# Token means and variances of a K/V projection summed on chip from the transposed activations, in place of rows read twice and means sent through memory

## The chip, the cores and the metric

The kernel runs on all 8 cores of one Trainium2 chip. Each core works alone: nothing is exchanged, and each computes the output of its own 1024 tokens. The metric is the device time of the slowest core in microseconds (us), as the median over runs.

## What is computed

One transformer block over 8192 tokens of width 2048: a linear-attention layer with a layer norm ahead of it, then a mixture-of-experts layer. This change touches the first half:

```python
xn = (x - mean(x)) / sqrt(var(x) + 1e-5)           # per token
q = relu(xn @ Wq); k = relu(xn @ Wk); v = xn @ Wv  # 32 heads of 64
kv = einsum('bhsd,bhse->bhde', k, v); ks = k.sum(s) # over all 8192 tokens
out = (q @ kv) / clip(q @ ks, 1e-6)
x = x + out @ Wo + bo
# then x + MoE(layernorm(x)): 8 experts, top 2, silu(x w1 + b1) w2 + b2
```

`kv` and `ks` are sums over all tokens, so every core projects K and V of all 8192 tokens, and Q and the rest of its own 1024 only.

## The kernel before

**Tiling.** Tokens go in 64 tiles `n` of 128; four tiles are a group `g` (16 groups, NG). The first 8 tiles are the core's own. Wk and Wv (bf16, 16 MB together) stay in SBUF as 8 column blocks `c` of 512: even `c` is K, odd `c` is V. The K/V stage is 512 items (NI): item `i` is group `i // 32`, block `(i // 4) % 8`, tile `i % 4` of the group; 16 matmuls (line 865) fill bank 6 or 7 of PSUM in turn, and ScalarE evicts it (lines 776 and 779), scaled by `rstd` of the token where x was only centred. After the first item of each second block `kv_products` (line 849, 16 matmuls) adds K^T V and the key sums of the two blocks before into banks 0 to 5.

**Input of an item.** TensorE wants x transposed, `xc_slot(n)` (bf16, 8 tiles deep). The host gives x twice: `xr` by rows and `xt` transposed, 1 MB a tile each in f32. SyncE's queue (SP) brings both in half tiles `r` of 512 KB, each through three slots. VectorE (DVE) does, group by group: `stats_group(g)`, bn_stats over the rows of four tiles (lines 520, 521, 524), the variance to ScalarE for the square root (line 761) and a reciprocal (line 528); then `sub_group(g)`, which subtracts the mean from the transposed pieces (line 552). There a token is a column, so its mean has to stand in every partition: SP writes the 512 means of the group to memory (`meand`, line 340), waits for them, and reads them back broadcast to all partitions (line 351). For the first two groups `rstd` takes the same way (lines 343, 354), the own tiles are normalized in full (lines 549, 550), and they are written to `xnt` for the Q projection later on.

**What sets the order.** All queues are written out by hand with semaphores. SP takes in order: 8 row pieces of a group, 3 transposed pieces, means out, means in, 5 transposed pieces. GpSimd (POOL) first loads Wk and Wv with a cast from f32 to bf16 (8 loads, 2 MB each as written), then from item 32 on, one each 7.5 items of line 865 (`pace()`, the last at item 444), issues 56 casts from memory to memory (Wq, Wo and the experts' w1, w2; lines 434 to 449). All of these run on the same 16 DMA engines as SP's loads.

**After the stage**, unchanged but for two places: Q projection (line 886), attention (898, 901), output projection (926), layer norm, routing, 23 blocks of expert work (1007, 1034).

## Time and profile before

| | us |
|---|---|
| median of 3 runs (2 others 3132.53 and 3156.7) | 3136.45 |
| the profiled execution, slowest core | 3147.04 |
| span of its slowest core (core 4) in the profile | 3145.5 |
| spans of its 8 cores | 3062.6 to 3145.5 |
| TensorE busy on core 4 | 2619.7 (83%) |
| VectorE, ScalarE busy | 638.8 (20%), 516.1 (16%) |
| HBM read, written by core 4 | 719.10 MB, 150.04 MB |

The profile is of one execution, taken on its slowest core; times in its rows count from the span's start. PE is TensorE, ACT ScalarE. "PEclk" is TensorE's granted clock, 1.00 being 2.4 GHz. A matmul's own time in a row (383 ns) overlaps with its neighbours; their pitch is read from runs of many of them. Rows on DMA give the size written, and the time from issue to landing.

### The profile page before, as it was taken

What the parts mean: (1) busy time and instruction counts of PE and PEld (TensorE: products, weight loads), DVE (VectorE), ACT (ScalarE), POOL (GpSimd) and SP (SyncE); (2) the same over time, 40 slices, a digit from 0 to 9 for tenths busy, and PEclk for the clock granted to TensorE, in tenths of its full rate; (3) what the DMA queues carried; (4) which work ended last, traced back from release to release, by engine and by line L of the source; (5) the groups of instructions that cost most, each with busy time, mean ns of one, the idle gap of its engine ahead of it and who ended that gap; (6) DMA issues with size and microseconds to landing.
All of it is one profiled execution on the core that took longest, in us unless ns stands there. A gap on an engine that the chain in (4) does not pass through costs nothing.

```text
span 3145.5 us, 33422 instructions; the slowest of 8 cores (3062.6 to 3145.5 us)
## 1 busy us (share of the span) xinstructions
PE 2619.7 (83%) x13329; PEld 1240.7 (39%) x13329; DVE 638.8 (20%) x1036; ACT 516.1 (16%) x698; POOL 313.6 (10%) x303
## 2 busy tenths in 40 slices
PE   0088979878969969979979889999999577877898
PEld 0034434333434434434434334444444333443444
DVE  1032020201211112012020202210235422222222
ACT  0011111111111111111111111111342111111111
POOL 1000000000000000000000000000102033333343
PEclk9999989989989989989989999999999798988999
DMA  9756989989979779897888988514223667878730
GB/s 174 118 140 109 123 142 109 157 96 132 158 113 148 117 114 156 122 144 135 114 138 98 164 105 129 151 37 159 96 102 133 211 195 225 268 177 249 217 109 1
DMA packets 111464, 439.07 MB, mean 140 GB/s; under 512 B 52336, under 2 KB 52608, under 8 KB 96464
## 3 DMA queue, kind: packets, MB, share of 16 engines
q0 software_dynamic: 36144, 238.11, 46.1%
q1 hardware_dynamic: 75168, 198.82, 26.1%
q8 instruction: 109, 1.79, 0.3%
q14 instruction: 43, 0.35, 0.1%
HBM read 719.10 MB, written 150.04 MB: 276 GB/s over the span
## 4 chain that ended last, share of the span: by engine, by line
PE 48%; DMA 42%; another core or an unknown queue 4%; DVE 4%; issue 2%; ACT 0%; SPq 0%; POOL 0%; DVEq 0%; POOLq 0%; ACTq 0%
PE PS L865 26%; DMA RM<-xr 14%; DMA RM<-xt 9%; DMA RX<-xn,RB 7%; PE PS L1034 7%; DMA RB<-meand 6%; PE PS L1007 5%; DMA meand<-mv 4%; PE PS L926 4%; PE PS L886 4%; DMA rstdd<-rstd 1%; DVE RX L552 1%; PE PS L990 1%; PE PS L849 1%
## 5 line engine op out<-in xcount | busy, mean ns | idle before, releaser
L865 PE MATMUL PS<-RW,RX 128*128 128x512 bf16 x8192 | 1806.3, 383 | 368.2 <-DVE RX L550 171.0
L865 PEld LDWEIGHTS PS<-RW,RX 128*128 128x128 bf16 x8192 | 803.5, 99 | 1343.3 <-issue 410.2
L552 DVE TENSOR_TENSOR RX<-RM,RB 128x1024 bf16<-128x1024 f32 x112 | 134.6, 1223 | 919.4 <-DMA RB<-meand 470.3
L776 ACT ACTIVATE RM<-PS,rstd 128x512 bf16<-128x512 f32 x224 | 153.9, 687 | 794.6 <-PE PS L865 794.6
L1007 PE MATMUL PS<-RW,RX 128*128 128x512 bf16 (+1 forms) x1104 | 244.6, 381 | 18.6 <-DMA RW<-w1b,RB 17.5
L779 ACT ACTIVATE RM<-PS,rstd 128x512 bf16<-128x512 f32 x224 | 153.6, 687 | 603.7 <-PE PS L865 603.7
L520 DVE BATCH_NORM_STATS2 st<-RM 128x6 f32<-128x512 f32 x128 | 88.8, 694 | 542.0 <-DMA RM<-xr 538.6
L1034 PE MATMUL PS<-RW,RM 128*128 128x512 bf16 x736 | 176.8, 396 | 3.4 <-DMA RW<-w2b,RB 3.4
L1007 PEld LDWEIGHTS PS<-RW,RX 128*128 128x128 bf16 x1104 | 111.2, 103 | 141.5 <-issue 45.5
L926 PE MATMUL PS<-RW,RX 128*128 128x512 bf16 x512 | 114.8, 383 | 0.0
L886 PE MATMUL PS<-RW 128*128 128x512 bf16 x512 | 113.0, 379 | 0.0
L1034 PEld LDWEIGHTS PS<-RW,RM 128*128 128x128 bf16 x736 | 73.0, 102 | 87.7 <-issue 17.8
L836 ACT ACTIVATE RM<-RM,RB 128x2048 f32<-128x2048 f32 x23 | 46.1, 2003 | 347.5 <-DVE RM L745 347.5
L445 POOL DMA_DIRECT2D w1b<-w x24 | 12.2, 509 | 774.4 <-PE PS L865 774.4
L521 DVE BATCH_NORM_STATS2 st<-RM 128x6 f32<-128x512 f32 x128 | 86.5, 676 | 0.0
L990 PE MATMUL PS<-cb,RX 128*128 128x128 bf16 x368 | 30.8, 250 | 64.7 <-DMA RX<-xn,RB 64.7
L718 DVE TENSOR_TENSOR RM<-PS,RM 128x512 f32<-128x512 f32 (+1 forms) x69 | 44.0, 645 | 197.9 <-PE PS L1007 120.5
L745 DVE TENSOR_TENSOR RM<-PS,RM 128x512 f32<-128x512 f32 x92 | 57.1, 683 | 129.6 <-PE PS L1034 129.6
L449 POOL DMA_DIRECT2D w2b<-w x24 | 12.2, 510 | 672.5 <-PE PS L865 672.5
L470 POOL DMA_INDIRECT RW<-w1b,RB x66 | 66.5, 1007 | 123.2 <-PE PS L1007 89.3
L886 PEld LDWEIGHTS PS<-RW 128*128 128x128 bf16 x512 | 50.1, 98 | 60.2
L926 PEld LDWEIGHTS PS<-RW,RX 128*128 128x128 bf16 x512 | 49.8, 99 | 59.3 <-issue 3.5
(132 smaller groups left out, 992.0 us busy)
## 6 DMA issues: line engine op xcount, KB each, us to landing
RM<-xr SPq DMA_DIRECT2D x128, 512.0 KB, 12.7
RM<-xt SPq DMA_DIRECT2D x128, 512.0 KB, 15.6
w1b<-w POOLq DMA_DIRECT2D x16, 2048.0 KB, 25.0
w2b<-w POOLq DMA_DIRECT2D x16, 2048.0 KB, 26.1
w1b<-w POOLq DMA_DIRECT2D x8, 1536.0 KB, 23.0
w2b<-w POOLq DMA_DIRECT2D x8, 1536.0 KB, 20.3
RW<-wk POOLq DMA_DIRECT2D x4, 2048.0 KB, 65.0
RW<-wv POOLq DMA_DIRECT2D x4, 2048.0 KB, 78.0
```

The lines of the kernel that those rows point to most:

```text
L470: E.indirect_dma_start(out=dst, out_offset=None, in_=table, in_offset=bass.IndirectOffsetOnAxis(ap=ix[:, b:b + 1], axis=0), bounds_check=b ...
L520: E.bn_stats(st[:, 12 * h:12 * h + 6], row_slot(r)[:, 0:512])
L521: E.bn_stats(st[:, 12 * h + 6:12 * h + 12], row_slot(r)[:, 512:1024]).then_inc(stats_done, 1)
L552: E.tensor_tensor(dst, src, mean, ALU.subtract).then_inc(sub_done, 1)
L776: E.activation(k_slot(q, t), bank(6 + i % 2), AF.Relu, scale=scale).then_inc(proj_evac, 1)
L779: E.activation(v_slot(q, t).rearrange("p (a k) -> p a k", k=130)[:, :, 0:128], bank(6 + i % 2).rearrange("p (a k) -> p a k", k=128), AF.Id ...
L865: ins = E.matmul(bank(6 + i % 2), xc_slot(n)[:, 128 * dt:128 * dt + 128], wspace(c)[:, 512 * dt:512 * dt + 512], start=(dt == 0), stop=(dt ...
L886: ins = E.matmul(bank(o + c), wq_pair(p)[:, 128 * dt:128 * dt + 128], xnT(dt)[:, 512 * c:512 * c + 512], start=(dt == 0), stop=(dt == NDT ...
L926: ins = E.matmul(bank(bk), attnT(p)[:, 128 * t:128 * t + 128], wo_pair(p)[:, 512 * c:512 * c + 512], start=(p == 0), stop=(p == NPAIR - 1))
L990: ins = E.transpose(bank16(h)[:, 128 * u:128 * u + 128], xg(b)[:, d0:d0 + 128], ident)
L1007: ins = E.matmul(bank(c, z - a), xTb(b)[:, 128 * dt:128 * dt + 128], w1p[c][:, (z - a) * dt:(z - a) * dt + z - a], start=(dt == 0), stop=( ...
L1034: ins = E.matmul(bank(4 + c), hT[:, 128 * ht:128 * ht + 128], w2p[g][:, 2048 * (ht - h0) + 512 * c: 2048 * (ht - h0) + 512 * c + 512], sta ...
```

## The change

`xr` is now read for the core's own 1024 tokens only, in the residual later on. Means and variances come from the transposed tile, a whole tile of 1 MB at a time through two slots (`xt_slot(n)`, half of `RM` that rows and pieces held). For tile n, DVE sums the tile's 16 blocks to 128 x 128 (`sum_x`, a reduce over a view with a stride of 128 elements), splits that into three bf16 parts (`in_parts`), and TensorE multiplies a matrix of ones with them, which leaves the token sums in every partition (`sums`); ScalarE scales them into `mean_bc(n)`; DVE subtracts in place; ScalarE copies the result to `xc_slot(n)` in two halves (`centred`) and squares the slot in place in two halves (`squared`); DVE reduces the squares, splits them, and TensorE sums these into a column, from which ScalarE takes `std` and DVE `rstd`. These sums use banks 6 and 7 in turn with the items; `sums_after` is the table that says after which item the mean of which tile and the variance of which are summed: one of each after every eighth item, and closer together ahead of and in group 0. ScalarE's copies and squares come 2, 3, 4 and 5 items behind.

The own tiles are now only centred; they go to memory as `xct`, and Q is left without its factor `rstd`, which falls out of the quotient; the clip's 1e-6 becomes a row of thresholds `thr` per token, from three more small matmuls.

```diff
+    def xt_slot(n):
+        return RM[:, 2048 * (n % 2):2048 * (n % 2) + 2048]
+
+    def mean_bc(n):
+        return RM[:, 4096 + 128 * (n % 2):4096 + 128 * (n % 2) + 128]
+
...
+    thr = RB[:, 0:1024]
...
+        return RW[:, 0:16384].rearrange("p (t k) -> p t k", t=NTT)[
+            :, 4 * c:4 * c + 4, 128 * dt:128 * dt + 128]
...
+
+    sums_before = [(0, None), (1, 0)]
+    sums_after = {0: (2, 1), 1: (3, 2), 2: (None, 3),
+                  5: (4, None), 11: (5, 4), 18: (6, 5), 24: (7, 6)}
+    for g in range(1, NG):
+        for j in range(4):
+            n = 4 * (g + 1) + j
+            if n <= NKT:
+                sums_after[32 * g + 8 * j] = (n if n < NKT else None, n - 1)
+    sums_at = sorted(sums_after)
...
+        for n in range(NKT):
+            if n >= 2:
+                if n - 2 < NTT:
+                    E.wait_ge(xc_rdy, 2 * (n - 2) + 2)
+                    E.dma_start(out=xct[n - 2], in_=xc_slot(n - 2)).then_inc(xct_out, 16)
+                E.wait_ge(sq_red, n - 1)
+            E.dma_start(out=xt_slot(n), in_=xt[n]).then_inc(xt_in[n % 2], 16)
...
+        def in_parts(total, part, rdy):
+
+            step(E.tensor_copy(part(0), total))
+            step(E.tensor_sub(total, total, part(0)))
+            step(E.tensor_copy(part(1), total))
+            step(E.tensor_sub(total, total, part(1)))
+            E.tensor_copy(part(2), total).then_inc(rdy, 1)
+
+        def sum_x(n):
+            E.wait_ge(xt_in[n % 2], 16 * (n // 2 + 1))
+            step(E.reduce_sum(xsum, xt_slot(n).rearrange("p (dt k) -> p k dt", dt=NDT), axis=AX.X))
+            in_parts(xsum, xpart, xpart_rdy)
 
         E.wait_ge(const_in, 16 * 4)
...
+        sum_x(0)
+        for n in range(NKT):
+            if n >= 1:
+                E.wait_ge(bank_evac, std_use[n - 1])
+                E.reciprocal(rstd[:, n - 1:n], std[:, n - 1:n]).then_inc(rstd_rdy, 1)
+            E.wait_ge(bank_evac, mean_use[n])
+            xv = xt_slot(n).rearrange("p (dt k) -> p dt k", dt=NDT)
+            E.tensor_tensor(xv, xv, mean_bc(n).unsqueeze(1).to_broadcast([128, NDT, 128]),
+                            ALU.subtract).then_inc(sub_done, 1)
+            if n + 1 < NKT:
+                sum_x(n + 1)
+            E.wait_ge(sq_done, 2 * n + 2)
+            ins = E.reduce_sum(qsum, xt_slot(n).rearrange("p (dt k) -> p k dt", dt=NDT), axis=AX.X)
+            ins.then_inc(sq_red, 1)
+            E.wait_ge(sq_red, n + 1)
+            in_parts(qsum, qpart, qpart_rdy)
+        E.wait_ge(bank_evac, std_use[NKT - 1])
+        E.reciprocal(rstd[:, NKT - 1:NKT], std[:, NKT - 1:NKT]).then_inc(rstd_rdy, 1)
 
         E.wait_ge(kv_mm, 4 * NG)
...
+        def sums_out(m, v):
+            bk = 6 + uses[0] % 2
+            uses[0] += 1
+            E.wait_ge(sum_mm, sums[0] + 1)
+            sums[0] += 1
+            if m is not None:
+                ins = E.activation(mean_bc(m), bank(bk, 128), AF.Copy, scale=1.0 / D)
+            if v is not None:
+                ins = E.activation(std[:, v:v + 1], bank(bk)[:, 128:129], AF.Sqrt, bias=eps_c,
+                                   scale=1.0 / D)
+                if v < NTT:
+                    ins = E.activation(thr[:, 128 * v:128 * v + 128], bank(bk)[:, 256:384],
+                                       AF.Sqrt, bias=teps_c, scale=1e-12 / D)
+            ins.then_inc(bank_evac, 1)
+
...
+        def centred(n, h):
+            if h == 0:
+                E.wait_ge(sub_done, n + 1)
+                if n == NTT:
+                    E.wait_ge(xct_out, 16 * NTT)
+            E.copy(xc_slot(n)[:, 1024 * h:1024 * h + 1024],
+                   xt_slot(n)[:, 1024 * h:1024 * h + 1024]).then_inc(xc_rdy, 1)
+
+        def squared(n, h):
+            E.wait_ge(xc_rdy, 2 * n + 2)
+            sl = xt_slot(n)[:, 1024 * h:1024 * h + 1024]
+            E.activation(sl, sl, AF.Square).then_inc(sq_done, 1)
...
+            bk = 6 + uses[0] % 2
+            uses[0] += 1
+            if c == 0:
+                E.wait_ge(rstd_rdy, n + 1)
             E.wait_ge(proj_mm, i + 1)
             if q >= 2:
                 E.wait_ge(kv_mm, q - 1)
-            scale = 1.0 if g < 2 else rstd[:, n:n + 1]
...
+                             bank(bk).rearrange("p (a k) -> p a k", k=128), AF.Identity,
+                             scale=rstd[:, n:n + 1]).then_inc(bank_evac, 1)
+            if i in sums_after:
+                m, v = sums_after[i]
+                sums_out(m, v)
+                if m is not None and i < 4:
+                    for h in range(2):
+                        centred(m, h)
+                    for h in range(2):
+                        squared(m, h)
+            for d, part in ((2, centred), (3, centred), (4, squared), (5, squared)):
+                m = sums_after[i - d][0] if i - d >= 4 and i - d in sums_after else None
+                if m is not None:
...
+        def sums(m, v):
+            bk = 6 + uses[0] % 2
+            if uses[0] >= 2:
+                E.wait_ge(bank_evac, uses[0] - 1)
+            uses[0] += 1
+            if m is not None:
+                E.wait_ge(xpart_rdy, m + 1)
+                for k in range(3):
+                    ins = E.matmul(bank(bk, 128), ones, xpart(k), start=(k == 0), stop=(k == 2),
+                                   skip_group_check=True)
+            if v is not None:
+                E.wait_ge(qpart_rdy, v + 1)
+                for k in range(3):
+                    ins = E.matmul(bank(bk)[:, 128:129], qpart(k), ones[:, 0:1],
+                                   start=(m is None and k == 0), stop=(k == 2),
+                                   skip_group_check=True)
+                if v < NTT:
+                    for k in range(3):
+                        ins = E.matmul(bank(bk)[:, 256:384], ones, qpart(k), start=False,
+                                       stop=(k == 2), skip_group_check=True)
+            ins.then_inc(sum_mm, 1)
+
+        for m, v in sums_before:
+            sums(m, v)
...
             if c == 0:
-                E.wait_ge(sub_done, 2 * n + 2)
+                E.wait_ge(xc_rdy, 2 * n + 2)
             if g == 0 and t == 0:
                 E.wait_ge(w_in[c], 16)
-            if i >= 2:
-                E.wait_ge(proj_evac, i - 1)
+            bk = 6 + uses[0] % 2
+            if uses[0] >= 2:
+                E.wait_ge(bank_evac, uses[0] - 1)
+            uses[0] += 1
             for dt in range(NDT):
-                ins = E.matmul(bank(6 + i % 2), xc_slot(n)[:, 128 * dt:128 * dt + 128],
+                ins = E.matmul(bank(bk), xc_slot(n)[:, 128 * dt:128 * dt + 128],
                                wspace(c)[:, 512 * dt:512 * dt + 512],
                                start=(dt == 0), stop=(dt == NDT - 1))
...
+            if i in sums_after:
+                m, v = sums_after[i]
+                sums(m, v)
```

The lines removed in the same places are those of `sync_program`, `stats_group`, `sub_group` and `root` above.

On SP, in a group of the middle of the stage, the queue before is this (`meand` the means in memory, `mv` the means in SBUF; brackets name the semaphores waited for):

```order
L351 DMA RB<-meand 128x512 [waits mean_out,sub_done]
L325 DMA RM<-xt 128x1024 [waits sub_done] x5
L332 DMA RM<-xr 128x1024 [waits stats_done] x8
L325 DMA RM<-xt 128x1024 [waits sub_done] x3
L340 DMA meand<-mv 128x4x1 [waits rstd_rdy]
L351 DMA RB<-meand 128x512 [waits mean_out,sub_done]
```

and in the kernel after, at the start:

```order
L354 DMA RM<-xt 128x2048 x2
L352 DMA xct<-RX 128x2048 [waits xc_rdy]
L354 DMA RM<-xt 128x2048 [waits sq_red]
L352 DMA xct<-RX 128x2048 [waits xc_rdy]
L354 DMA RM<-xt 128x2048 [waits sq_red]
```

and from tile 9 on to the end of the stage:

```order
L352 DMA xct<-RX 128x2048 [waits xc_rdy]
L354 DMA RM<-xt 128x2048 [waits sq_red] x55
L358 DMA RW<-xct 128x8x2048 [waits xct_out,proj_mm]
L363 DMA RW<-wqb 128x4x2048 [waits wq_cast,proj_mm]
```

What moved: rows, means out and means in are gone; each load of a whole tile waits for the reduction of the squares two tiles back (`sq_red`), and for the first 8 tiles a write of 512 KB (`xct`) goes ahead of it on the queue.

On VectorE, group 2 before: the last two operations of its statistics, its eight subtractions, and the first of the next group's statistics:

```order
L526 TENSOR_SCALAR ve<-mv 128x4
L528 RECIPROCAL rstd<-sd 128x4
L552 TENSOR_TENSOR RX<-RM,RB 128x1024 x8
L520 BN_STATS st<-RM 128x6
L521 BN_STATS st<-RM 128x6
L520 BN_STATS st<-RM 128x6
L521 BN_STATS st<-RM 128x6
```

and after, one tile in the middle of the stage (L525 the reciprocal of tile n - 1, L528 the subtraction of tile n, L516 the sum of tile n + 1, L508 to L512 its split, L533 the sum of the squares of tile n, with the first row of its split):

```order
L525 RECIPROCAL rstd<-std 128x1 [waits bank_evac]
L528 TENSOR_TENSOR RM<-RM 128x2048 [waits bank_evac]
L516 TENSOR_REDUCE RM<-RM 128x128 [waits xt_in0]
L508 CAST RM<-RM 128x128 [waits dve_self]
L509 TENSOR_TENSOR RM<-RM 128x128 [waits dve_self]
L510 CAST RM<-RM 128x128 [waits dve_self]
L511 TENSOR_TENSOR RM<-RM 128x128 [waits dve_self]
L512 CAST RM<-RM 128x128 [waits dve_self]
L533 TENSOR_REDUCE RM<-RM 128x128 [waits sq_done]
L508 CAST RM<-RM 128x128 [waits sq_red]
```

What moved: the sum of the next tile, with its wait for the load (`xt_in`), now stands ahead of the reduction of this tile's squares, and the load after next waits for that reduction.

On TensorE, after, around one row of the table (L915 the items, L871 `kv_products`, L887 and L892 the sums; before there is only L865 in the place of L915 and L849 in that of L871):

```order
L915 MATMUL PS<-RW,RX 128x512 [waits bank_evac]
L915 MATMUL PS<-RW,RX 128x512 x15
L871 MATMUL PS<-RM 128x129 [waits bank_evac]
L871 MATMUL PS<-RM 128x129 x15
L887 MATMUL PS<-RM,cb 128x128 [waits bank_evac,xpart_rdy]
L887 MATMUL PS<-RM,cb 128x128 x2
L892 MATMUL PS<-cb,RM 128x1 [waits qpart_rdy]
L892 MATMUL PS<-cb,RM 128x1 x2
L915 MATMUL PS<-RW,RX 128x512 [waits bank_evac]
```

What moved: six short matmuls stand between `kv_products` and the next item, with waits for both splits of DVE.

## Rows read from the trace of the kernel before

**Rows 1.** windows by stage: us, busy us (instructions) per engine, PEclk, DMA share, GB/s
```profile
168.00:301.00 133.00, 121.24 (x578) 55.11 (x579) 47.97 (x56) 19.09 (x33) 0.51 (x1) 0.97 0.58 131
301.00:2000.00 1699.00, 1510.59 (x7508) 705.20 (x7506) 275.93 (x390) 284.86 (x430) 27.96 (x55) 0.95 0.88 131
2000.00:2223.00 223.00, 223.00 (x1117) 104.66 (x1115) 18.48 (x25) 42.70 (x63) 0.00 (x0) 1.00 0.28 88
2223.00:3145.00 922.00, 764.88 (x4133) 375.72 (x4130) 279.76 (x539) 167.95 (x170) 275.34 (x231) 0.92 0.54 169
```

**Rows 2.** line 865 on PE: ns min/median/max, first and last start us
```profile
L865 PE MATMUL PS<-RW,RX x8192: 376/379/634, 168.3 to 2223.3; 128*128 128x512 bf16 x200
```

**Rows 3.** timeline of PE around the end of item 32: start us, us
```profile
273.26 27.79 PE L865 MATMUL PS<-RW,RX 128*128 128x512 bf16 x128
300.89 1.10 PE L849 MATMUL PS<-RM 128*128 128x129 bf16 x16
301.83 27.79 PE L865 MATMUL PS<-RW,RX 128*128 128x512 bf16 x128
```

**Rows 4.** waits: us in total, times, longest us
```profile
DVE st L520 <- DMA RM<-xr: 538.6, 79, 40.0
DVE RX L552 <- DMA RB<-meand: 470.3, 12, 80.9
...
DVE RX L552 <- DMA RM<-xt: 358.5, 59, 28.0
```

**Rows 5.** DMA queues and issues of 301 to 2000 us: KB each, us to landing
```profile
q0 software_dynamic: 4213, 108.70, 56.3%
q1 hardware_dynamic: 38731, 112.66, 31.6%
...
RM<-xr SPq DMA_DIRECT2D x104, 512.0 KB, 16.8
RM<-xt SPq DMA_DIRECT2D x104, 512.0 KB, 17.0
w1b<-w POOLq DMA_DIRECT2D x16, 2048.0 KB, 25.0
```

**Rows 6.** DMA queue of 2000 to 2200 us, mostly without casts
```profile
q1 hardware_dynamic: 4525, 18.60, 29.6%
```

**Rows 7.** chain that ended last, 100 to 170 us: start us, us, what
```profile
103.32 51.13 another core or an unknown queue
```

**Rows 8.** groups by line and shape: busy us, mean ns, idle before
```profile
L776 ACT ACTIVATE RM<-PS,rstd 128x512 bf16<-128x512 f32 x224 | 153.9, 687 | 794.6 <-PE PS L865 794.6
...
L552 DVE TENSOR_TENSOR RX<-RM,RB 128x1024 bf16<-128x1024 f32 x112 | 134.6, 1223 | 919.4 <-DMA RB<-meand 470.3 <-DMA RM<-xt 358.5 <-PE PS L865 90.3
...
L794 ACT ACTIVATE RM<-RM 128x1024 f32<-128x1024 f32 x16 | 16.9, 1057 | 20.4 <-DVE RM L575 20.4
...
L761 ACT ACTIVATE sd<-ve 128x4 f32<-128x4 f32 x16 | 3.2, 200 | 108.4 <-DVE ve L526 108.4
...
L761 ACT ACT_TABLE_LOAD x1 | 1.3, 1283 | 100.3 <-DVE ve L526 100.3
```

**Rows 9.** timeline of DVE in the first 103 us: start us, us, instruction
```profile
12.29 0.69 DVE L520 BATCH_NORM_STATS2 st<-RM 128x6 f32<-128x512 f32 x1 [0.27 <-DMA RM<-xr]
...
26.24 0.69 DVE L520 BATCH_NORM_STATS2 st<-RM 128x6 f32<-128x512 f32 x1 [12.30 <-DMA RM<-xr]
...
98.29 0.69 DVE L520 BATCH_NORM_STATS2 st<-RM 128x6 f32<-128x512 f32 x1 [12.24 <-DMA RM<-xr]
...
99.68 0.26 DVE L524 BATCH_NORM_AGGREGATE mv<-st 128x2 f32<-128x24 f32 x1
100.05 0.17 DVE L526 TENSOR_SCALAR ve<-mv 128x4 f32<-128x4 f32 x1
```

**Rows 10.** loads of xt, 160 to 2240 us
```profile
DMA to landing us min/median/max: 3.6/15.5/61.8
```

**Rows 11.** casts into w1b, 500 to 2000 us
```profile
DMA to landing us min/median/max: 16.4/24.4/33.8
```

193 lines of the change are left out of this document (58 added, 135 removed).

## Prediction

> **What bounds it now.** Read the windows by stage first [rows 1]. The last window, all that follows the K/V stage, takes 922 us and the change hardly touches it. In 2000 to 2223 us TensorE is never idle and holds a granted clock of 1.00; in 301 to 2000 us it is busy for 1510.6 of 1699 us with the DMA share at 0.88. So TensorE is the limit only where the casts have ended. Its line 865 starts at 168.3 us and ends at 2223.3 us [rows 2]. Undisturbed, 8 items take 27.63 us and the `kv_products` behind them 0.94 us [rows 3]: 3.454 us an item, 28.57 us a tile. In the window of 168 to 301 us stand 578 matmuls, which are 33 items of 16 and three times 16 of `kv_products`, so item 32 ends at 300.9 us [rows 1, 3]. The other 479 items need 479 x 3.454 + 60 x 0.94 = 1711 us; they took 2223.3 - 300.9 = 1922. That is 211 us of stalls, and before them 168 us in which TensorE had nothing.
>
> The waits say why [rows 4]: VectorE waited 538.6 us for rows, 470.3 us for means on their way back from memory, 358.5 us for transposed pieces. The DMA rows say why these are slow [rows 5]: the casts take 56.3% of the 16 engines and SP's queue 31.6%. Where the casts are gone, 18.60 MB took 29.6% of 200 us, 3.2 us a MB [rows 6]; beside them a piece of 512 KB lands after 16.8 or 17.0 us [rows 5]. It is the turn beside a cast that costs, not the bytes. At the start two small writes of means and rstd needed 51.13 us, behind weights and pieces [rows 7].
>
> **Taken away.** All loads of rows in the stage, both ways of the means, and with them half of SP's bytes: of 31.6% some 16% stay. With that the four-tile step goes too, in which all means of a group had to be there before its first subtraction.
>
> **Added on TensorE.** Six short matmuls a tile in the steady part. `kv_products` makes 16 in 0.94 us, 59 ns each [rows 3]: 0.35 us. The item behind waits for its bank's eviction, 0.69 us [rows 8], which lies under the 0.94 + 0.35 us of other work. A tile then takes 28.92 us. 57 such places after item 32: +20 us; with the clock unchanged.
>
> **Added on ScalarE.** Four pieces of 1024 columns a tile at 1.06 us and two short ones at 0.2 to 0.3 us, beside 8 evictions at 0.69 [rows 8]: 10.3 of 28.9 us. No two of the long ones share an item, and 0.69 + 1.06 is under 3.45, so no eviction is late. Square may or may not need a table of its own; two loads of 1.28 us a tile [rows 8] would still fit.
>
> **Added on VectorE.** Subtraction 2 x 1.22 = 2.45 us [rows 8]. Each split is five dependent operations; two such in a row start 0.37 us apart [rows 9], at 128 columns I take 0.4, so 2.0 us. The two reductions of 2048 elements, with a stride of 512 bytes, have no row here. The nearest is line 552, 1.19 ns an element [rows 8]: R = 2.45 us. I take that, keep 4.9 for the range, and see no reason for less. Together some 11.5 of 28.9 us.
>
> **The chain of a tile.** Let T be the end of the sums on TensorE. ScalarE has the mean at T+0.8, VectorE has subtracted at T+3.5 and summed the next tile at T+7.9, if it is there. ScalarE's second square stands behind the eviction of the fifth item after: 5 x 3.454 + 0.7 + 1.06 = T+19.1. Squares reduced at T+21.6, split at T+23.6. The next sums are at T+28.9: slack 5.3 us. All of this lies beside the items.
>
> **The load.** Load n+2 is issued at T+21.6. VectorE takes it ahead of the next reduction of squares, so it must be there 4.45 us before the next T+19.1: within 22.0 us of its issue nothing moves, up to 27.3 us the slack takes it, once. Loads run one at a time: a tile cannot take less than L + 4.45 + 2.45 = L + 6.9 us. What is L for 1 MB? Beside casts the median of the pieces is 15.5 us, with up to three in the queue [rows 10]; a cast lands after 16.4 to 33.8, median 24.4 us [rows 11], and one is issued each 7.5 items, 26.8 us. A load that comes with a new cast shares turns with all of it, one that comes late waits a few us: I take 5 to 28 us, mean 16. The mean is well under 22. But the phase of load against cast moves only 1.8 us a tile, so bad ones come in a row: 28, 26.2, 24.4, 22.6 exceed 22 by 13 us together, 8 more than the slack, once in 15 tiles. Casts run beside 50 tiles: 27 us; for long casts (33.8) and bursts (61.8 was seen) I add half of that. Stalls: 40 us where there were 211.
>
> **The start.** Beside the weight loads six pieces landed between 26.24 and 98.29 us, 14.4 us each, 8 rows of 4 KB for each DMA engine [rows 9]. Tile 0 is there at 12.3 us as now; tile 1 has as many turns as one piece: 26.7. From load 2 on an `xct` write goes ahead, so 28.8 us and 1 for the issue. Sum of tile 1 at 31.2, squares of 0 at 33.6, load 2 at 63; 67.5 and 69.9; load 3 at 99; 103.4 and 105.9; load 4 at 135; 139.5, squares of tile 2 long done, those of tile 3 at 142, split at 144. Then TensorE may take item 3; the weights have come by then as fast as needed. From there the rows of the table are 3, 6, 7, 6 and 8 items apart; two of them come 2 us late, and the sums take 2 more: 30 items and 3 `kv_products` later item 32 ends at about 144 + 103.6 + 2.8 + 6 = 257 us, 44 less than 300.9.
>
> That tile 1 takes 14.4 us rests on shares by turns: its rows in memory are 8 KB, one to a turn. If shares went by bytes it would be 28.8: loads 1, 2 and 3 there at 41, 91 and 141 us, load 4 near 160 with the weights gone, item 3 at 170, 26 us later. The Trainium skill ("DMA: Bandwidth & Descriptors", Queues, rings and completion order) has turns: an engine goes round its queues at the grain of a packet. By it the start stays as summed; the pieces in the rows are all of one size and can't tell the two apart, so both ends stay in the range.
>
> **Sum.** Against the profile's own 3147.0 (span 3145.5 and 1.5 around it): 3147 - 44 - 211 + 20 + 40 = 2952. The median of the runs lies 10.6 lower than the profiled one; part of that is luck in stalls that vanish, so I take 4 off: **2948 us**. Own range 2885 to 3015: the start 28 better (turns of 1.3 us where 1.8 were seen, over 56 turns) or 26 worse, stalls 5 to 85.
>
> **Rivals.**
> *Reductions at half speed* (R = 4.9): slack 2.9, a tile at least L + 11.8, so the limit for L is 17.1; 28 down in steps of 1.8 exceeds it by 38 us in 15 tiles, 3.3 times 35 = 117 in place of 27, with the start's eight reductions 20 more: about 3058.
> *Reductions far slower, slower than before.* For it: nothing on VectorE in this trace reads with such a stride. With R three times 2.45 the tile needs L + 16.7 = 32.7 us against 32.1 before (1922 us for 479 items), and the start's gain is gone: no change. Beyond it decides; at four times (9.8) the splits are ready at T+30.9 and the loop takes L + 21.6 = 37.6 us: 60 x 5.5 = 330 slower, about 3480. Against: neither line 552 nor the others show a rate that hangs on layout.
> The Trainium skill ("SBUF — State Buffer", The DMA port swizzle) speaks for this rival: it says that each access which crosses into a new line of 16 bytes pays, and here every element does. No row here shows it or denies it.
> *Loads longer than taken*, L at the median cast, 24.4, on average: 31.3 us a tile, 50 x 2.4 = 120 us in place of 40: 3030.
> *The stage was not bound by loads at all*: excluded, since TensorE without casts keeps its pace [rows 1].
>
> **Chances.** Forecast 0.66; half speed 0.14; longer loads 0.10; far slower 0.05 and no change 0.03; better than its range 0.02. Range 2885 to 3065, which takes in the first and the third rival and leaves out the other two. This kernel can be told from no change at about 1%: faster 0.92 (the forecast, what lies below it, and the two middle rivals), same 0.03, slower 0.05.
>
> **What would show it.** Reductions: mean of the TENSOR_REDUCE rows, 2.45. Start: first long run of line 915 near 144 us, item 32 ended near 257. Loop: landing of the loads, median near 16, TensorE's stalls 20 to 85 us, waiting for VectorE's splits when loads are long. Windows from 260 us on at a clock of 0.98 or more and a DMA share near 0.8. K/V stage ended near 2028, the rest 922 still. It is wrong if VectorE's idle time is gone, if ScalarE's evictions come late, or if the casts, now at TensorE's full pace, fill the engines.

## The result and the profile after

| | us |
|---|---|
| after: 2926.09, 2926.41, 2928.45; median | 2926.41 |
| before: 3132.53, 3136.45, 3156.7; median | 3136.45 |
| ratio after to before, 95% interval | 0.928 [0.923, 0.934] |
| the profiled execution of after; span of its slowest core, core 5 | 2926.09; 2924.4 |
| spans of its 8 cores | 2898.2 to 2924.4 |
| HBM read by that core (719.10 MB before) | 647.27 MB |

The change makes the kernel 7% faster. Left out here and below are executions in which one die ran at a much lower clock. First two lines of the page of after, core 5: busy time by engine, and the chain that ended last.

```profile
PE 2627.2 (90%) x13737; PEld 1258.3 (43%) x13737; DVE 1057.3 (36%) x1436; ACT 792.6 (27%) x1074; POOL 313.2 (11%) x303
...
PE 81%; DMA 13%; DVE 3%; issue 1%; ACT 1%; POOL 0%; DVEq 0%; SPq 0%; POOLq 0%; ACTq 0%
```

VectorE and ScalarE work more than before (1057 us for 639, 793 for 516), TensorE 7.5 us more; and yet the span is shorter, as TensorE now ends most of the chain. The windows by stage of after, core 5, with the columns of [rows 1] (us, busy us and instructions of PE, PEld, DVE, ACT, POOL, then PEclk, DMA share, GB/s):

```profile
0.00:160.00 160.00, 43.45 (x201) 19.43 (x202) 60.20 (x70) 27.39 (x41) 9.74 (x16) 0.77 0.83 160
160.00:260.00 100.00, 92.75 (x466) 43.31 (x465) 41.58 (x48) 32.33 (x48) 0.51 (x1) 0.93 0.23 69
260.00:1760.00 1500.00, 1499.26 (x7811) 713.04 (x7809) 634.14 (x728) 505.36 (x731) 27.93 (x55) 1.00 0.68 110
1760.00:2010.00 250.00, 249.01 (x1265) 117.33 (x1263) 52.35 (x66) 66.47 (x92) 1.63 (x1) 1.00 0.25 89
2010.00:2924.00 914.00, 742.71 (x4005) 365.19 (x4003) 269.04 (x525) 161.09 (x163) 273.37 (x231) 0.91 0.56 162
```

The third row is the finding: 1499.26 us busy of 1500, where [rows 1] had 1510.6 of 1699. Line 915, the items, answers to line 865 of [rows 2]:

```profile
L915 PE MATMUL PS<-RW,RX x8192: 376/379/634, 39.1 to 1984.1; 128*128 128x512 bf16 x200
```

The stage ends at 1984.1 us, not 2223.3. The timeline of TensorE in after, core 5, shows item 3 (135.57), the two late sums (line 892 with a wait), the end of item 32 (258.78) and the steady pace behind it; [rows 3] is its counterpart:

```profile
135.57 11.92 PE L915 MATMUL PS<-RW,RX 128*128 128x512 bf16 x48
...
174.16 0.22 PE L892 MATMUL PS<-cb,RM 128*128 128x1 bf16 x3 [3.77 <-DVE RM L512]
...
228.06 0.22 PE L892 MATMUL PS<-cb,RM 128*128 128x1 bf16 x3 [2.92 <-DVE RM L512]
...
258.78 1.10 PE L871 MATMUL PS<-RM 128*128 128x129 bf16 x16
...
260.13 27.79 PE L915 MATMUL PS<-RW,RX 128*128 128x512 bf16 x128
...
288.69 0.33 PE L887 MATMUL PS<-RM,cb 128*128 128x128 bf16 x3
288.86 0.22 PE L892 MATMUL PS<-cb,RM 128*128 128x1 bf16 x3
288.94 27.79 PE L915 MATMUL PS<-RW,RX 128*128 128x512 bf16 x128
```

From 260.13 to 288.94 is one tile: 28.81 us, for 28.57 before, so the six short matmuls cost 0.24 us: 0.17 for the three of 128 columns (line 887), 0.08 for the three of one column (line 892). The waits of after up to 2100 us (in total, times, longest), core 5:

```profile
DVE RM L533 <- ACT RM L765: 432.9, 50, 16.2
...
DVE RM L516 <- DMA RM<-xt: 304.7, 38, 19.1
...
PE PS L887 <- DVE RM L512: 75.5, 4, 23.1
...
PE PS L892 <- DVE RM L512: 47.6, 7, 25.9
```

VectorE waited 1367.4 us for transfers in three rows [rows 4] and waits 304.7 us for loads now. What is new are waits for ScalarE: 432.9 us for the squares, and 242.0 us for `std` in a row not shown. Next to nothing of it reaches TensorE after item 32: all but 0.6 us of its own two rows above lies in the first 230 us. The transfers of after from 260 to 1760 us, by queue (packets, MB, share of 16 engines), to be set beside [rows 5]:

```profile
q0 software_dynamic: 4208, 108.53, 57.9%
q1 hardware_dynamic: 7486, 54.52, 10.1%
```

And the landing of the loads of xt, 290 to 1800 us, and then of the casts into w1b, 300 to 2000 us (the counterparts of [rows 10] and [rows 11]):

```profile
DMA to landing us min/median/max: 4.8/10.9/23.3
...
DMA to landing us min/median/max: 14.3/20.9/23.5
```

A load of 1 MB now lands after 10.9 us in the median, where one of 512 KB took 15.5; a cast after 20.9, not 24.4. Last, the groups by line of after (busy us, mean ns, idle before):

```profile
L533 DVE TENSOR_REDUCE RM<-RM 128x128 f32<-128x2048 f32 x64 | 233.6, 3650 | 433.1 <-ACT RM L765 432.9
...
L516 DVE TENSOR_REDUCE RM<-RM 128x128 f32<-128x2048 f32 x64 | 233.8, 3654 | 304.7 <-DMA RM<-xt 304.7
...
L528 DVE TENSOR_TENSOR RM<-RM 128x2048 f32<-128x2048 f32 x64 | 146.7, 2292 | 14.9 <-ACT RM L745 14.3
```

A reduction takes 3.65 us, 1.78 ns for each of the 2048 elements read.

### The profile page after: what moved, and what is told of

Same layout as the page of the kernel before. It is cut to its first block, busy times and chain, and to the rows that moved or that the text cites. A ratio compares the mean times of both kernels' runs of the same rounds, so it can differ in the third digit from the quotient of the medians.

```text
span 2924.4 us, 35471 instructions; the slowest of 8 cores (2898.2 to 2924.4 us)
## 1 busy us (share of the span) xinstructions
PE 2627.2 (90%) x13737; PEld 1258.3 (43%) x13737; DVE 1057.3 (36%) x1436; ACT 792.6 (27%) x1074; POOL 313.2 (11%) x303
## 3 DMA queue, kind: packets, MB, share of 16 engines
HBM read 647.27 MB, written 150.00 MB: 273 GB/s over the span
## 4 chain that ended last, share of the span: by engine, by line
PE 81%; DMA 13%; DVE 3%; issue 1%; ACT 1%; POOL 0%; DVEq 0%; SPq 0%; POOLq 0%; ACTq 0%
PE PS L915 58%; DMA RX<-xn,RB 7%; PE PS L1087 6%; PE PS L1060 5%; DMA RM<-xt 5%; PE PS L939 4%; PE PS L979 4%; PE PS L871 2%; DMA RW<-w1b,RB 2%; DVE RM L533 1%; PE PS L1043 1%; DVE RM L516 1%; PE PS L1072 0%; PE PS L887 0%; PE PS L991 0%
## 5 line engine op out<-in xcount | busy, mean ns | idle before, releaser
L915 PE MATMUL PS<-RW,RX 128*128 128x512 bf16 x8192 | 1791.4, 381 | 1.5 <-ACT RM L791 0.8
L915 PEld LDWEIGHTS PS<-RW,RX 128*128 128x128 bf16 x8192 | 799.8, 98 | 961.2 <-issue 17.5
L533 DVE TENSOR_REDUCE RM<-RM 128x128 f32<-128x2048 f32 x64 | 233.6, 3650 | 433.1 <-ACT RM L765 432.9
L788 ACT ACTIVATE RM<-PS,rstd 128x512 bf16<-128x512 f32 x256 | 176.3, 689 | 668.2 <-PE PS L915 668.2
L516 DVE TENSOR_REDUCE RM<-RM 128x128 f32<-128x2048 f32 x64 | 233.8, 3654 | 304.7 <-DMA RM<-xt 304.7
L791 ACT ACTIVATE RM<-PS,rstd 128x512 bf16<-128x512 f32 x256 | 176.3, 689 | 545.7 <-PE PS L915 545.7
L1060 PEld LDWEIGHTS PS<-RW,RX 128*128 128x128 bf16 x1104 | 112.4, 104 | 157.6 <-issue 64.3
L528 DVE TENSOR_TENSOR RM<-RM 128x2048 f32<-128x2048 f32 x64 | 146.7, 2292 | 14.9 <-ACT RM L745 14.3
L759 ACT CAST RX<-RM 128x1024 bf16<-128x1024 f32 x128 | 132.5, 1038 | 10.2 <-DVE RM L528 10.2
L765 ACT ACTIVATE RM<-RM 128x1024 f32<-128x1024 f32 x128 | 133.9, 1049 | 0.4
L525 DVE RECIPROCAL rstd<-std 128x1 f32<-128x1 f32 x63 | 10.3, 164 | 258.5 <-ACT std L747 242.0
L856 ACT ACTIVATE RM<-RM 128x512 bf16<-128x512 f32 (+1 forms) x69 | 40.6, 592 | 196.0 <-DVE RM L698 196.0
L887 PE MATMUL PS<-RM,cb 128*128 128x128 bf16 x192 | 21.6, 223 | 75.5 <-DVE RM L512 75.5
## 6 DMA issues: line engine op xcount, KB each, us to landing
wqb<-wq POOLq DMA_DIRECT2D x4, 2048.0 KB, 22.8
```

Source lines behind the costliest of these rows:

```text
L516: step(E.reduce_sum(xsum, xt_slot(n).rearrange("p (dt k) -> p k dt", dt=NDT), axis=AX.X))
L528: E.tensor_tensor(xv, xv, mean_bc(n).unsqueeze(1).to_broadcast([128, NDT, 128]), ALU.subtract).then_inc(sub_done, 1)
L533: ins = E.reduce_sum(qsum, xt_slot(n).rearrange("p (dt k) -> p k dt", dt=NDT), axis=AX.X)
L759: E.copy(xc_slot(n)[:, 1024 * h:1024 * h + 1024], xt_slot(n)[:, 1024 * h:1024 * h + 1024]).then_inc(xc_rdy, 1)
L765: E.activation(sl, sl, AF.Square).then_inc(sq_done, 1)
L788: E.activation(k_slot(q, t), bank(bk), AF.Relu, scale=rstd[:, n:n + 1]).then_inc(bank_evac, 1)
```

## Where the time went

The prediction's sum, with what each term measured on the profiled executions:

| term | predicted | measured | from |
|---|---|---|---|
| start, to the end of item 32 | -44 | -42.1 | 258.8 for 300.9 |
| stalls after item 32 removed | -211 | -211 | [rows 1, 2, 3] |
| sums on TensorE | +20 | +14 | 57 x 0.24 us |
| stalls left | +40 | 0 | 1984.1 - 258.8 = 1725.3 = 1711 + 14 |
| the rest, after the stage | 0 | +18 | 2924.4 - 1984.1 = 940.3, for 922.2 |

3147.0 - 42.1 - 211 + 14 + 0 + 18 = 2926. So two questions were open: why no stall was left, and where the 18 us of the rest come from. Behind them stood a third, whether the stalls went with the rows' traffic or with the trip of the means.

## Experiments on the cause of the stalls

My theory was that the structure of before stalled it: all of a group waits for means that go to memory and back, beside casts. The rival was traffic: half of SP's bytes less, and pieces land sooner in any structure. Four kernels, one chip, on which before took 3107.5 us. Each has one profile; the profiles, core by core, carry the verdict rather than the total. They are set beside the profiles of before and after, which are from another chip. Stalls are counted as in the prediction, from the end of item 32 to the last item, less 1711 us, on the six cores on which all matmuls were recorded: 128 to 212 us in before's profile.

**The rows' bytes back in the changed kernel.** Each tile is loaded once more, in two pieces of 512 KB into a spare place.

```diff
             E.dma_start(out=xt_slot(n), in_=xt[n]).then_inc(xt_in[n % 2], 16)
+            for h in range(2):
+                if n + h > 0:
+                    E.wait_ge(row_in, 16 * (2 * n + h))
+                E.dma_start(out=RM[:, 5120:6144], in_=xt[n, :, 1024 * h:1024 * h + 1024]
+                            ).then_inc(row_in, 16)
```

> The kernel after, with the removed traffic put back and nothing else: behind each load of a tile on SP's queue the same tile is loaded once more, in two pieces of 512 KB, to a spare place that nobody reads (computes the same output). Two theories of where the 239 us between the ends of the K/V stage (2223 us before on core 4, 1984 after on core 5) came from. Traffic: it was the megabyte of rows a tile beside the casts. Then loads of line 354, median 10.9 us beside the casts, go to 20 us or more, TensorE waits for the splits again (line 887), and the stage ends at 2100 us or later. Structure: it was the way of the means through memory and the step of four tiles. Then a load still lands within its 22 to 25 us, and the stage ends before 2030 us; only the start is some 20 to 40 us later, since the weights share turns with more.

Measured: 2980.36 us. The stage ended at 2013.6 to 2019.8 us on cores 0 to 3, 6 and 7 (1975.4 to 1984.1 in after), and at 2035.5 and 2038.7 on cores 4 and 5, whose granted clock was 0.78 from 170 to 300 us. Timeline of TensorE on core 0, the end of item 32, and the window of 600 to 1780 us on core 7:

```profile
289.25 1.10 PE L878 MATMUL PS<-RM 128*128 128x129 bf16 x16
```

```profile
600.00:1780.00 1180.00, 1179.88 (x6146) 561.14 (x6145) 498.67 (x575) 397.75 (x574) 22.41 (x44) 1.00 0.77 145
```

All of the loss is in the start: on core 0 item 32 ended at 289.3 us for 254.4 in after, and the stage 34.8 us later (2013.6 for 1978.8). After it the core's DMA engines carry 145 GB/s, more than before had (131, [rows 1]), and TensorE is busy for 1179.88 of 1180 us. In the changed structure the rows' bytes cost nothing once the weights are in.

**Before without the trip.** Means and rstd aren't written out nor read back, and the buffers they went to hold ones; the centring is thereby left out.

```diff
             E.wait_ge(rstd_rdy, g + 1)
-            ...
-                E.dma_start(out=meand[g].rearrange("(t p) -> p t", p=128),
-                            in_=mcol).then_inc(mean_out, 16)
...
-            E.dma_start(out=bc(i), in_=meand[g:g + 1, :].to_broadcast([128, 512])
-                        ).then_inc(bc_in[i], 16)
...
-            E.wait_ge(bc_in[i], 16 * bc_count(g, i))
...
+        step(E.memset(RB[:], 1.0))
```

> The kernel before without the way of the means and of rstd through memory (lines 340 to 354 and the waits for them); it subtracts a constant instead, so the centring is left out of the computation. All rows and transposed pieces are still loaded, all statistics still made. Structure theory: the trip held both the start (51.13 us in the chain) and each group (470.3 us of VectorE's waits); line 865 starts near 115 us, and the stage ends near 2000 us. Traffic theory: rows and pieces still queue beside the casts, VectorE's waits move to the rows, the start gains its 50 us and the stage still ends at 2120 us or later.

Measured: 2927.34 us, spans of 2901.6 to 2925.8. Windows of its slowest core (1):

```profile
125.00:301.00 176.00, 170.88 (x834) 78.99 (x835) 62.76 (x77) 27.68 (x49) 1.01 (x2) 0.99 0.67 151
301.00:1761.00 1460.00, 1460.00 (x7361) 687.93 (x7359) 271.15 (x385) 280.47 (x421) 27.42 (x54) 1.00 0.90 146
```

TensorE never stops in 1460 us with a DMA share of 0.90, all rows loaded and statistics computed from them. The stage ended at 1957.5 to 1964.3 us, 40 us earlier than I expected and 20 earlier than in after, though its items start at 124.5 us or later: from there it runs straight through, while after makes its first items one tile at a time. The rest took 942 to 963 us and can't be compared: other values, so other routing. No core has a stall after item 32. The stalls need the trip. The edit takes away two things at once, the time until the means are back and the standing of SP's queue, in which five pieces wait behind the means; which of them weighs more isn't separated. The step of four tiles is still there in VectorE's order, and costs nothing without the trip.

**Before without the rows.** The 128 row pieces and their statistics are left out; means and rstd of constants still make the trip.

```diff
-            for r in range(8 * g, 8 * g + 8):
-                ...
-                E.dma_start(out=row_slot(r), in_=xr[128 * n:128 * n + 128,
-                                                    1024 * (r % 2):1024 * (r % 2) + 1024]
-                            ).then_inc(row_in[r % 3], 16)
...
-                    E.bn_stats(st[:, 12 * h:12 * h + 6], row_slot(r)[:, 0:512])
...
+        step(E.memset(mv[:], 1.0))
```

> The kernel before without the loads of rows and their statistics (lines 520 to 524 and 332; means and variances are constants, so the statistics are left out of the computation). The way of means and rstd through memory stays, as do the groups of four. Traffic theory: with half of SP's bytes gone the stage's stalls of 211 us after item 32 fall under 50, end near 2000 us or earlier. Structure theory: each group's means still go out and back beside the casts (median 21.4 us for the way back alone), but with nothing to wait for ahead of it the trip can be made early, so this theory too allows a fall; it would leave 80 us or more of stalls and VectorE's longest waits at the means.

Measured: 3077.14 us; stage ended at 2036.7 to 2110.3 us (2137 to 2223 in before's profile). Waits of core 4 up to 2223 us:

```profile
DVE RX L535 <- DMA RB<-meand: 523.1, 13, 63.1
DVE RX L535 <- DMA RM<-xt: 378.0, 53, 38.0
```

The end of item 32 on core 4, in the timeline of TensorE:

```profile
284.24 1.10 PE L833 MATMUL PS<-RM 128*128 128x129 bf16 x16
```

With half of the x traffic left, VectorE's wait for means on core 4 is as long as in [rows 4]: 523.1 us for 470.3. But of TensorE's stalls only 36 to 110 us are left (71 on core 4: 2066.5 - 284.2 - 1711), a mean of 63 where before's profile has 175. (On this chip the cores of before were 44 us faster in the mean than in that profile, so some 130 may be the fairer figure.) That lies between the two expectations, under 50 and 80 or more, and fits neither theory alone: the rows made the stalls two to three times as long, and the trip stalls TensorE without them. The edit removes more than bytes: the means no longer wait for rows, so the trip can start early.

**Before with its casts behind the stage.** One line, so all 56 casts start after item 511.

```diff
-            E.wait_ge(proj_mm, 32 + (15 * m) // 2)
+            E.wait_ge(proj_mm, NI)
```

> The kernel before with all 56 casts of the other weights issued behind the K/V stage, in place of one each 7.5 items (same output; the kernel as a whole becomes much longer, only the stage is looked at). If the casts are what makes rows, pieces and means late, the stalls of 211 us after item 32 (which ended at 300.9 us on core 4) fall to 20 or less and the stage ends between 2010 and 2040 us, with loads of 512 KB landing in 5 to 8 us. If the way through memory or the step of four tiles is slow by itself, stalls of 80 us or more remain.

Measured: 3859.84 us in all, since the rest then waits for weights; the stage alone is what was asked. Core 4, its window and its wait for means up to 2100 us:

```profile
301.00:1900.00 1599.00, 1599.00 (x8064) 752.44 (x8062) 293.38 (x413) 306.23 (x462) 0.00 (x0) 1.00 0.29 75
```

```profile
DVE RX L552 <- DMA RB<-meand: 299.7, 14, 22.4
```

The trip and the rows are there, TensorE is busy in all of 1599 us, and a wait of at most 22.4 us for means (80.9 in [rows 4]) is covered. The stage ended at 1990.7 to 2014.5 us, and pieces landed after 7.2 us in the median. Shown by the three kernels: the stalls of before were the trip of the means beside casts. Take either away and they are gone, take the rows away and a third to a half stays.

## Experiments on the new loop

**Both reductions twice.** A second copy of each, and in a later run a third.

```diff
+            for _ in range(2):
-            step(E.reduce_sum(xsum, xt_slot(n).rearrange("p (dt k) -> p k dt", dt=NDT), axis=AX.X))
+                step(E.reduce_sum(xsum, xt_slot(n).rearrange("p (dt k) -> p k dt", dt=NDT), axis=AX.X))
```

> The kernel after with both reductions over the tile (lines 516 and 533, measured 3.65 us each) made twice (same output). By the chain of a tile the splits of the squares are ready at 19.1 + 7.3 + 1.5 = 27.9 us of 28.8, and a tile cannot take less than a load's landing + 1.5 + 14.6 = L + 16.1 us: with L = 10.9 on the median 27, so the pace holds by less than 1 us, and only loads over 12 us stall it. Expected: 20 to 80 us of stalls after item 32, at the sums; start some 20 to 30 us later; in all 2960 to 3030 us. Rival, that VectorE's own chain is far from deciding and only the loads matter: under 2950.

Measured: 2993.03 us, stage ended at 2026.4 to 2069.0 us. Windows of core 5, and TensorE's wait for splits from 300 to 2000 us:

```profile
0.00:300.00 300.00, 153.44 (x709) 69.05 (x710) 165.45 (x137) 62.84 (x94) 10.25 (x17) 0.80 0.52 109
300.00:1760.00 1460.00, 1439.41 (x7341) 678.68 (x7340) 962.84 (x785) 473.24 (x684) 26.41 (x52) 0.98 0.52 106
```

```profile
PE PS L895 <- DVE RM L512: 20.5, 8, 7.4
```

The stage ended 81 us later than on core 5 of after. Up to 300 us 709 matmuls are done where after has 869; at 5.2 a us (7811 in 1500 us of after) that is 31 us. Stalls in the loop are 20.5 us in 8 places. The remaining 30 us fall together with a granted clock of 0.98: 7341 matmuls took 1439 busy us, where at after's pace they take 1409. Why the clock was lower there isn't shown; on core 1, where it was 1.00, the stage ended 45 us later than on core 1 of after. A reduction of 7.3 us doesn't stall every tile. (Before has one execution on that chip, 3116.68 us, in which cores 0 to 3 had a granted clock of 0.94 and the others 0.95 or more, so it is not used as a measure.)

> The kernel after with both reductions made three times, 10.95 us each (same output). It is the case in which the prediction had the change turn to slower. By the chain, the splits are ready at 19.1 + 10.95 + 1.5 = 31.5 us of 28.8, and a tile takes at least L + 10.95 + 10.95 + 1.5 = L + 23.4: with L = 10.9 it is 34.3 us, 60 tiles x 5.5 = 330 us more in the stage and 40 more at the start: about 3290 us, slower than the kernel before. If loads land sooner when the pace falls (L = 8), 31.5 to 32 us a tile and 3130. Rival, that the stage is held by the loads' turns beside the casts and VectorE's chain overlaps them: under 3060.

Measured: 3337.34 us, where before took 3081 on that chip. Core 3, waits from 260 to 2400 us, and VectorE's timeline, two sums nine tiles apart:

```profile
PE PS L895 <- DVE RM L512: 277.1, 58, 12.3
```

```profile
374.03 11.27 DVE L517 TENSOR_REDUCE RM<-RM 128x128 f32<-128x2048 f32 x3 [1.97 <-DMA RM<-xt]
...
690.71 11.22 DVE L517 TENSOR_REDUCE RM<-RM 128x128 f32<-128x2048 f32 x3 [0.90 <-DMA RM<-xt]
```

Now nearly every tile stalls: 58 places for 8. Squares are summed and split at T+19.1 + 10.95 + 1.5 = T+31.6, over 28.8 before any load is late, and then the loads come on top: (690.71 - 374.03) / 9 = 35.2 us a tile, where I expected 34.3. TensorE's granted clock is 0.93 from 278 to 2300 us. This is the case of the rival "reductions far slower", and it is slower than before by 8%. The rival had put its turning point at 7.35 us; at 7.3 the kernel, at 2993 us, was still 71 us under the fastest execution of before on any chip (3064). So the turning point lies between 7.3 and 10.95 us. An estimate from the measured median of a load: L + 2 + 2R reaches the old 32.1 us a tile at R = (32.1 - 2 - 10.9) / 2 = 9.6 us.

**Each load as two with rows of 4 KB.** Same bytes, twice the rows, so twice the turns.

```diff
-            E.dma_start(out=xt_slot(n), in_=xt[n]).then_inc(xt_in[n % 2], 16)
+            for h in range(2):
+                E.dma_start(out=xt_slot(n)[:, 1024 * h:1024 * h + 1024],
+                            in_=xt[n, :, 1024 * h:1024 * h + 1024]).then_inc(xt_in[n % 2], 16)
```

> The kernel after with each load of a tile as two of 512 KB with rows of 4 KB in memory, 16 packets for each DMA engine where there were 8 (same bytes, same output). If a queue gets turns beside the weights and the casts, whatever a packet holds: tile 1 is there at about 40 us where it was 28, each later load at the start takes 10 to 13 us more, item 3 starts near 175 us where it started at 135.6 (less if the weights end first), and in the stage the median landing rises from 10.9 to 14 to 18 us, still under 22, without stalls: end of the stage 20 to 40 us later. If shares go by bytes: nothing moves by more than 5 us.

Measured: 2937.27 us; stage ended at 1998.0 to 2003.7 us. Timeline of VectorE on core 4, the sums of tiles 1 to 3, first with half rows and then of after:

```profile
38.44 3.58 DVE L518 TENSOR_REDUCE RM<-RM 128x128 f32<-128x2048 f32 x1 [16.57 <-DMA RM<-xt]
...
84.12 3.58 DVE L518 TENSOR_REDUCE RM<-RM 128x128 f32<-128x2048 f32 x1 [31.05 <-DMA RM<-xt]
...
127.37 3.58 DVE L518 TENSOR_REDUCE RM<-RM 128x128 f32<-128x2048 f32 x1 [28.22 <-DMA RM<-xt]
```

```profile
27.02 3.58 DVE L516 TENSOR_REDUCE RM<-RM 128x128 f32<-128x2048 f32 x1 [5.85 <-DMA RM<-xt]
60.32 3.58 DVE L516 TENSOR_REDUCE RM<-RM 128x128 f32<-128x2048 f32 x1 [18.68 <-DMA RM<-xt]
91.98 3.58 DVE L516 TENSOR_REDUCE RM<-RM 128x128 f32<-128x2048 f32 x1 [16.62 <-DMA RM<-xt]
```

Each of the three loads adds 11 or 12 us to the delay, 11.4, 23.8 and 35.4 us in sum, at equal bytes. (On cores 0 and 3 tile 0 was late by 8 to 9 us too.) Beside the weight loads it is the number of rows, or of transfers, that costs and not the bytes; the edit doubles both. The Trainium skill ("DMA: Bandwidth & Descriptors", Queues, rings and completion order) has an engine go round its queues and change only between packets; the start of this trace agrees with it.

Two expectations missed. Item 3 came at 151.6 to 155.2 us on six cores, not at 175, as the weights had landed before load 4. And in the stage, where 14 to 18 us were expected, the halves landed after a median of 9.0 us on core 5:

```profile
DMA to landing us min/median/max: 3.2/9.0/21.5
```

From the issue of the first half to the landing of the second it was 8.9 to 12.1 us in the median, core by core, where the whole load of after takes 7.5 to 11.6. Beside casts, twice the rows cost next to nothing. The landings tell why. In after, 285 of 416 loads (all cores, 290 to 1800 us) were issued while a cast was moving, and every one of them landed behind that cast, by 1.4 to 6.6 us, 2.5 in the median. The 70 that met no cast took 4.7 to 7.7 us, the 61 that met one issued after them 4.6 to 8.0. So a load takes what is left of the cast and some 2.5 us. Turns fit this, by an estimate: 4208 packets of the casts' queue for 55 casts are 5 packets an engine for each cast, and a load has 8 rows there, so either kind of load outlasts the cast.

## Experiments on the start, and a faster version

In after the loads of the start wait behind the `xct` write and behind VectorE's order. Two edits, timed beside after itself on a further chip, on which after had a median of 2919.6 us and the ratio 0.950 [0.946, 0.954], before's executions there being shorter (3064 to 3083).

> The kernel after, unchanged, as the measure for e6 and e10 on the same chip: 2920 to 2930 us, item 3 at 135 us, item 32 ended at 258 us, the stage's last item at 1984 us.

**The write of `xct` behind the next load.**

```diff
             if n >= 2:
-                if n - 2 < NTT:
-                    E.wait_ge(xc_rdy, 2 * (n - 2) + 2)
-                    E.dma_start(out=xct[n - 2], in_=xc_slot(n - 2)).then_inc(xct_out, 16)
                 E.wait_ge(sq_red, n - 1)
             E.dma_start(out=xt_slot(n), in_=xt[n]).then_inc(xt_in[n % 2], 16)
+            if 2 <= n < NTT + 2:
+                E.wait_ge(xc_rdy, 2 * (n - 2) + 2)
+                E.dma_start(out=xct[n - 2], in_=xc_slot(n - 2)).then_inc(xct_out, 16)
```

> The kernel after with one change of order on SP: for the first tiles the write of xct (512 KB) is issued behind the load of the next tile and not ahead of it (same output). At the start a load then waits for its own 8 turns beside the weights, not for 16: tile 2 is summed from about 50 us where it was 61.7, each of the loads 2, 3, 4 takes some 9 us less. Item 3 near 108 us where it was 135.6, item 32 ended near 232, in all 25 us less: about 2902. Rival: the weights, not the tiles, hold the start; then item 3 comes earlier but the items behind it wait for blocks of Wk and Wv, and it is 2915 or more.

Measured: median 2916.05 us, ratio to before 0.950 [0.946, 0.954]: no gain that can be told. At item 3 core 7 is 4 us ahead of the unchanged kernel on that chip (128.7 for 132.5), not 27 as expected. The premise was wrong: load 2 takes 20.1 us from issue to landing on core 7 without a write ahead of it and 23.2 with one, and loads 3 and 4 take 20.5 and 21.6 us for 21.1 and 21.2. So a write ahead costs a load 3 us at most, and beside the weights a load takes 20 us without one, not 14.4. Core 7 then gives its 4 us back. Its waits from 225 to 330 us:

```profile
ACT RX L759 <- DMA xct<-RX: 10.9, 1, 10.9
```

ScalarE may write tile 8 only when all eight writes are out, since it takes the place of tile 0; the last write now stands behind one more load. TensorE waited 6.7 us for what ScalarE did next. The rival's figure, 2915 or more, came out for another reason than the rival's, as no item waited for weights.

**In addition, the squares of tiles 0 to 3 ahead of the next tile's sum.**

```diff
-            if n + 1 < NKT:
+            if 4 <= n and n + 1 < NKT:
                 sum_x(n + 1)
...
             in_parts(qsum, qpart, qpart_rdy)
+            if n < 4:
+                sum_x(n + 1)
```

> e6 and in addition, for the first four tiles only, VectorE reduces the squares of tile n ahead of the sum of tile n + 1 (same output). Their squares are made at once, so the reduction need not wait for the next load, and the load after next is issued some 10 to 25 us earlier, two in flight. What is left is a chain of VectorE and ScalarE of about 18.4 us a tile (2.3 + 4.4 + 5.0 + 5.0 + 1.7): item 3 near 90 us, item 32 ended near 212, the stage 45 us earlier than after: about 2880. Rival: two loads in flight share the turns beside the weights, so tiles come no faster than 14 us each plus writes, or the last block of weights (there at about 150 us) is late: 2895 to 2905, like e6.

Measured: 2898.74, 2901.27 and 2904.6 us, ratio to before 0.945 [0.939, 0.950]. The result is the rival's: with two loads in flight loads 3 and 4 take 31 and 41 us on core 5, item 3 comes at 99.4 to 100.0 us where 90 was expected, and item 32 ended at 232.3 us on core 5, not at 212. That is 18 us ahead of the unchanged kernel on that core and chip (250.4). The same wait for `xct` took 12.7 us there and cost TensorE 8.4. In the median it is 18 us under after and the fastest version here, by 0.6%; the intervals of the two ratios overlap, but the slowest of its three is 11 us under the fastest of after's five.

## Experiments on the rest

After the stage the instructions are nearly those of before, yet the slowest core took 940 us for 922. From the first matmul of Q to the end, cores 4 to 7 rose by 15 to 24 us and cores 0 to 3 changed by -1 to +6. All eight cores of after reach this point within 9 us of each other (1977.7 to 1986.4), where in before they were 86 us apart (2139.7 to 2225.6). The theory: neighbours that load weights at the same moment cost each other time. In both kernels below GpSimd makes 12 indirect loads of w1b rows ahead of Q's projection; an index out of range moves nothing. In one, 6 of them move 2 MB on each core, in the other 0, 12, 0, 0, 0, 12, 6 and 6.

```diff
+        for j in range(12):
+            E.indirect_dma_start(
+                out=RX[:, 0:8192], out_offset=None, in_=w1b[0],
+                in_offset=bass.IndirectOffsetOnAxis(ap=dl[:, j:j + 1], axis=0),
+                bounds_check=last_row, oob_is_err=False).then_inc(dl_done, 16)
+            E.wait_ge(dl_done, 16 * (j + 1))
```

> The kernel after with a delay ahead of the Q projection: GpSimd makes twelve indirect loads one behind the other, of which on every core the first six move 2 MB each and the others find no row; TensorE waits for the last (same output). It is the control of e9b, which is the same program with other numbers in a table. All cores reach the Q projection together, as they do in the kernel after. Expected: from the first matmul of the Q projection to the end 938 to 942 us on cores 4 to 7 and 914 to 928 on cores 0 to 3, as after.

> The same program as e9a; by its table the twelve loads move data 0, 12, 0, 0, 0, 12, 6 and 6 times on cores 0 to 7, so that core 1 comes to the Q projection some 60 to 85 us behind core 0, core 5 as much behind core 4, while 2 and 3 stay together, and 6 and 7. Theory: in the kernel before, cores 4 and 5 were 86 us apart there, and 6 and 7 were 23 apart, and the rest took 918 to 925 us; after, they are within 9 us and it takes 939 to 942, because two neighbouring cores that load the same experts' weights at the same time get less from memory. Then the rest takes 915 to 930 us on cores 4 and 5 and stays at 939 to 942 on 6 and 7, while 2 and 3 do not move. Rival: it is the change itself (where buffers lie in memory) and not the time at which cores arrive; then no core moves by more than 4 us against e9a. Second rival: the die matters and not the pair; then 6 and 7 fall as well.

Measured: 3009.48 us together, 3018.42 and 3019.86 apart. From the first matmul of Q to the end, by core (start of Q in brackets):

| core | together | apart | difference |
|---|---|---|---|
| 0 | 922.5 (2061.8) | 910.2 (2032.7) | -12.3 |
| 1 | 924.0 (2067.2) | 913.9 (2101.4) | -10.1 |
| 2 | 913.6 (2067.7) | 915.5 (2023.2) | +1.9 |
| 3 | 912.7 (2072.0) | 909.4 (2031.0) | -3.3 |
| 4 | 935.5 (2072.3) | 917.5 (2026.1) | -18.0 |
| 5 | 928.6 (2068.1) | 913.2 (2103.6) | -15.4 |
| 6 | 928.1 (2067.8) | 944.7 (2065.2) | +16.6 |
| 7 | 925.7 (2063.3) | 940.4 (2069.8) | +14.7 |

Both pairs that were pulled apart (0 and 1, 4 and 5) fell by 10 to 18 us with the same instructions, and cores 2 and 3, 4 and 8 us apart, stayed within 3.3. The control itself came out at 925.7 to 935.5 us on cores 4 to 7, not at 938 to 942, so it holds only part of the rise that was to be explained. Cores 6 and 7, together in both, rose by 15 to 17 us, but not for this reason alone: their granted clock from the first matmul of Q on was 0.88 and 0.89 in the second kernel and 0.91 in the first. The windows of 2600 to 2700 us on core 6, first together and then apart:

```profile
2600.00:2700.00 100.00, 81.14 (x446) 41.03 (x451) 26.16 (x47) 14.78 (x16) 40.79 (x39) 0.93 0.71 184
```

```profile
2600.00:2700.00 100.00, 87.08 (x394) 40.98 (x399) 23.80 (x42) 14.58 (x15) 37.35 (x36) 0.78 0.67 173
```

These are single profiled executions. The others bear the theory out for cores 4 and 5, in the kernels that compute the same: 2 to 4 us apart at the start of Q the rest took 929 to 940 us (after, its repetition, rows back, half rows, together), 10 to 13 us apart 916 to 928 (the four kernels with two or three reductions and with the start changed), 77 and 86 us apart 913 to 923 (apart, before). So when neighbours arrive does move the rest, by about as much as was to be explained. Whether it hangs on the pair, the die or the memory they share stays open, and so does why only cores 4 to 7 paid in after.

## Why the prediction was right, and which steps were not

The mechanism held: without the group's trip through memory the stage is bound by TensorE. The forecast of 2948 us was 22 above 2926. That is closer than its terms were: the stalls left came out 40 us lower than forecast and the sums on TensorE 6, and the rest of the kernel took back 18.

- **The start** was right in sum (item 3 at 135.6 for 144, item 32 at 258.8 for 257), by two misses that offset: the loads came sooner than 36 us apart (sums of tiles 1 to 3 at 27 to 28, 60 to 62 and 92 to 93 us where 26.7, 63 and 99 stood), and the longer reductions gave it back, with sums late by 3.8 and 2.9 us. Turns, not bytes, was the right choice between the two bounds, by which tile 1 was to come at 26.7 or 41. But the price of a load with a write ahead was not 28.8 us: loads 2, 3 and 4 took 24.7, 21.5 and 22.8 on core 5.
- **Sums on TensorE**: 0.24 us a tile for 0.35. The three matmuls of 128 columns took 57 ns each, near the 59 of `kv_products`; the three of one column took 27 and had been priced at 59 as well. No eviction was late by over 1 us.
- **VectorE's reduction** was mis-sized: 3.65 us, 1.5 times the 2.45 taken from line 552, between the two bounds (2.45 and 4.9) and right in their middle. It left the limit for a load at 28.9 - 7.3 - 2.0 = 19.6 us and not 22.0, and the slack at about 4 us. The loop needs more than twice 3.65 before it stalls in every tile. The Trainium skill ("SBUF — State Buffer", The DMA port swizzle) charges accesses that cross into new 16-byte lines. By that rule the reduction would cost more than line 552, and it does, by half. No run here changed the stride alone, so the cause of the 1.5 isn't shown.
- **"I take 5 to 28 us, mean 16"** is the step that failed, and with it the 40 us of stalls left. Loads took 4.8 to 23.3 us on core 5, median 10.9, mean 11.6. As shown above, a load takes what is left of the cast that moves, and some 2.5 us; casts are shorter than they were (20.9 us in the median instead of 24.4 into w1b), and a load that meets none takes 5 us. The pieces of before landed 4.8 us behind their cast in the median and one in twenty over 22 us behind it, with up to two others in their queue. How much of the fall from 16 is owed to the shorter casts and how much to the emptier queue isn't separated. Here two misses met, and that was luck: with the measured reduction (limit 19.6, slack 4.1) and loads as I took them, the same sum gives 3.3 times 20 and half of that again, 99 us of stalls in place of 40, as an estimate. The short loads made both figures void.
- **The phase argument** was right, which makes the miss instructive. The timeline of VectorE in after, core 5, sums of the tiles in one drift of loads against casts:

```profile
1171.90 3.66 DVE L516 TENSOR_REDUCE RM<-RM 128x128 f32<-128x2048 f32 x1 [14.52 <-DMA RM<-xt]
...
1195.14 3.66 DVE L516 TENSOR_REDUCE RM<-RM 128x128 f32<-128x2048 f32 x1 [8.95 <-DMA RM<-xt]
...
1225.70 3.66 DVE L516 TENSOR_REDUCE RM<-RM 128x128 f32<-128x2048 f32 x1 [10.62 <-DMA RM<-xt]
...
1254.08 3.65 DVE L516 TENSOR_REDUCE RM<-RM 128x128 f32<-128x2048 f32 x1 [10.19 <-DMA RM<-xt]
...
1274.18 3.66 DVE L516 TENSOR_REDUCE RM<-RM 128x128 f32<-128x2048 f32 x1 [1.49 <-DMA RM<-xt]
...
1308.39 3.69 DVE L516 TENSOR_REDUCE RM<-RM 128x128 f32<-128x2048 f32 x1 [6.88 <-DMA RM<-xt]
...
1334.00 3.65 DVE L516 TENSOR_REDUCE RM<-RM 128x128 f32<-128x2048 f32 x1 [3.70 <-DMA RM<-xt]
...
1359.03 3.64 DVE L516 TENSOR_REDUCE RM<-RM 128x128 f32<-128x2048 f32 x1
```

Loads are quick for some tiles (4.8 to 8.6 us for the seven issued from 947 to 1120 us), then one is issued 1.6 us behind a cast and takes 23.3 us (the wait of 14.52). The next seven are issued 5 to 12 us behind their casts and take 14.0, 19.5, 19.0, 10.3, 15.7, 12.5 and 6.8 us: less and less of a cast, though not evenly, since casts differ in length. That is the row foreseen. But its head of 23.3 us is 3.7 over the limit of 19.6, none of the others is over it, and the slack of 4 takes it. With 28 at the head of the row it would not have.

- **The rest** was taken as unchanged at 922 us and took 940. That a change ahead of a stage moves when neighbouring cores enter it was no term of mine.
- **The rivals**: half speed and longer loads did not come; the far slower one is a real case, as the tripled reductions show, but its turning point lies between 7.3 and 10.95 us a reduction, by the estimate near 9.6, where 7.35 was worked out with loads of 16 us.

## What to carry to other kernels

A small transfer on the path of a whole group (statistics out and back) costs the latency of the queues beside bulk transfers, not its bytes; take away the trip before the traffic. When a load's duration is carried over from a profile, don't carry its median: look at what it moved beside, how much of that was left when it was issued, and what stood ahead of it in its own queue. And where a loop has slack, price its worst case against the slack: 3.7 us over with 4 in hand is nothing, and three times the reduction is 400 us.

## What the runs showed of the hardware that was not expected

- A reduction in f32 along a stride of 512 bytes takes 1.78 ns an element, where the subtraction over the same tile takes 1.12 (2292 ns for 2048).
- Beside the casting weight loads at the start, 1 MB in one transfer with rows of 8 KB comes 11 to 12 us sooner on core 4 than in two with rows of 4 KB.
- Later on, a load issued while a cast moves never landed ahead of that cast (285 of 285), and its rows hardly mattered: it landed 1.4 to 6.6 us behind the cast.
- In identical instructions on unconnected cores, the time of the last 900 us fell by 10 to 18 us on the two pairs of cores that were made to arrive some 70 us apart.
- Before's stalls differ by chip and core (3064 to 3157 us over three chips); the version without them stays within 2915 to 2929 us on two chips in all but one of its eight executions (2945.5 us, in which two cores had a granted clock of 0.89 from 300 to 600 us). So the same change is worth 5% on one chip and 7% on another.
